# Each expert's down projection moved from one round behind its gate projection to two, with three buffers for its input

## The chip, the cores and the metric

The kernel runs on 8 cores of one Trainium2 chip. Every core runs the same program on 2 of the 16 sequences and exchanges nothing with the others. The metric is the device time in microseconds of the slowest core. The engines are called PE (matrix products), DVE (vector), ACT (activations), POOL (GpSimd) and SP (which issues every DMA).

## What is computed

A layer of gated attention and a mixture of experts on layer-normed tokens, both added to the input. Cut to what matters:

```python
x = tokens                                  # 16 x 512 x 256
xn = layernorm(x)
# attention: 16 heads, keys of 16, values of 64
sim = l2norm(q) @ l2norm(k).T;  attn = relu(sim) ** 2
agg = attn @ l2norm(v)
a = tanh(|agg|) * agg / |agg| * tanh(silu(gates))
# experts: 16 routed (top 4 of 16 by a grouped router) and 2 shared, inner width 128
h_e = silu(xn @ gate_w[e].T) * (xn @ up_w[e].T)
ffn = sum_e combine[:, e] * (h_e @ down_w[e].T) + shared
out = x + a @ Wout + ffn
```

## The kernel before

The kernel holds all weights in SBUF. A float32 number is kept as two float16 halves, high and low, and a product of two such numbers is three float16 products summed in PSUM (high by high, low by high, high by low). The layout is transposed for the experts: the hidden values `hf` of one expert are 128 inner columns by 512 tokens.

One core does its two sequences one after the other; the code calls them batches `b`, and this text calls them the first and the second. Each batch is a run of 16 rounds (`i` = 0 to 15) and a closing part. The order of instructions on every engine is written out by hand; semaphores are the only links between engines. Round `i` on PE is:

- `gate_up(b, "g", i, wk)`: the gate product of expert `i`, 6 matmuls of 512 columns into the bank `wk`. It waits for `hf_done`, since `wk` also held the previous up product, which DVE read for `hf`.
- `down(b, i - 1)`: the down product of the previous expert, 12 matmuls of 256 columns into `acc` (lines 1637 to 1639). It waits for `h_hi` and `h_lo`, the two halves of that expert's hidden values.
- in some rounds, products for the values, queries or keys (`project_values`, `queries_keys`), partly of the next batch
- `gate_up(b, "u", i, ...)`: the up product of expert `i`, into `wk` again; it waits for `silu_done`, that is for ACT to have read the gate product
- in some rounds `head_sums`, `turn_tokens`, `router`, `combine_rows`
- `values` of two steps of the previous round (line 1613; they wait for the squared scores), then `scores` of two steps (line 1591).

The halves come about so: DVE's `hidden(b, e)` writes `hf` (line 768), ACT's `hidden_hi` copies it to float16 as `hh` (line 1325), and POOL subtracts that from `hf` to give `hl` (line 1480). On ACT `hidden_hi` is the last step of a round, behind all else of that round.

Experts 0 to 8 and 9 to 17 have different weight scales. Their down products collect in the same two banks, so DVE empties the banks once between the groups: `finish_early` (line 837) runs after the last down product of the first group, and the first one of the second group waits for it (`early_done`).

In the first batch the experts' weights are split into halves while the rounds run: ACT's `high_chunk` (lines 1288 and 1290) and DVE's `low_chunk` (lines 889 and 892), one chunk a round, and two in the rounds of `EXTRA_AT` = 8, 10, 12, 14. The second `high_chunk` of such a round waits for DVE to have finished the first chunk, and the `relu` of the next round stands behind it on ACT.

After the rounds PE does gate and up products of experts 16 and 17, a last `head_sums`, the 8 products of the attention gates, the last down products, and the output products (`output`). DVE's closing chain is: weigh the heads with rows that DMAs bring (`weigh_heads`, line 806), `weigh` and `hidden` of expert 17, `head_norms` and the steps of `head_scales`, then the products that feed the output.

Names that the steps below use: `sg` is the silu of the gate product (ACT, line 1316), `ring` holds the scores after relu (ACT, line 1303) and their squares (DVE, line 749).

Of the kernel before, what the change touches and what calls it, by code (L numbers as in the profile page):

```python
# [24 lines left out]
F16 = mybir.dt.float16  # L25
# [6 lines left out]
P = 128  # L32
# [67 lines left out]
WEIGHED = 4  # L100
NC_ = 4
RSQRT_STEPS = 11
ROUTE_STEPS = 32
# [33 lines left out]
def build_layer(nc, x, wa, w_exp, w_out, w_router, bias, ident, head_sel, row_table, tri, out):  # L137
    with ExitStack() as ctx:
        def sb(name, shape, dt=F32):
            return ctx.enter_context(nc.sbuf_tensor(name, shape, dt))  # L140
# [73 lines left out]
        v_sb = sb("v_sb", [P, NB, H * DV])  # L214
        rows_sb, mix = sb("rows_sb", [P, P]), sb("mix", [P, NB, ROWS])
        stats = sb("stats", [P, NB, 6])
# [19 lines left out]
        hf = sb("hf", [P, 2, T])  # L236
        hh, hl = sb("hh", [P, 2, T], F16), sb("hl", [P, 2, T], F16)
        comb = sb("comb", [P, NC_, T])
# [9 lines left out]
        al = [al2[:, 0, :], al2[:, 1, :], spare[0][:, 1, :], spare[1][:, 1, :]]  # L248
        an_a, an_y, an_t = sb("an_a", [P, 2, P]), sb("an_y", [P, P]), sb("an_t", [P, P])

# [90 lines left out]
        def stage(b, n):  # L341


            return (hh, hl)[n - 2][:, :, :] if b == 0 and n >= 2 else qk_st[:, n % 2, :, :]

# [202 lines left out]
        def _(dve):  # L548
# [498 lines left out]
            def body(b, last):  # L1047
# [10 lines left out]
                for i in range(ROUNDS + 1):  # L1058
# [31 lines left out]
                    if not last and i in QK_AT:  # L1090
                        and_light(lower_qk(nb, QK_AT.index(i), unit_bank))
                    if i == EARLY:
                        and_light(finish_early(b))
# [54 lines left out]
        def _(act):  # L1148
            a = nc.scalar.activation

            def turned(b, n):


                act.wait_ge(x_full, upto(b, 2, n + 1))
                act.wait_ge(r_full, upto(b, 1, 0))
                act.wait_ge(xh_done, upto(b, 1, 0))
                act.wait_ge(xl_done, upto(b, 1, 0))
                a(xf[:, :, half_cols(n)], sim[2 + n][:, :].rearrange("p (m t) -> p m t", m=KD),
                  ACT.Copy).then_inc(xf_done, 1)
# [158 lines left out]
            def hidden_hi(b, n):  # L1318

                act.wait_ge(hf_done, upto(b, EA, n + 1))  # L1320
                act.wait_ge(down_done, upto(b, EA, n - 1))
                if b == 0 and n == 0:
                    for k in range(2):
                        act.wait_ge(qk_kept[2 + k], 32)
                a(hh[:, n % 2, :], hf[:, n % 2, :], ACT.Copy).then_inc(h_hi, 1)  # L1325

# [132 lines left out]
        def _(pool):  # L1459
# [16 lines left out]
            def body(b, last):  # L1476
                for n in range(EA):
                    pool.wait_ge(h_hi, upto(b, EA, n + 1))
                    pool.wait_ge(down_done, upto(b, EA, n - 1))
                    tt(hl[:, n % 2, :], hf[:, n % 2, :], hh[:, n % 2, :], ALU.subtract).then_inc(h_lo, 1)  # L1480
                    if n in UNIT1_AT:
# [14 lines left out]
        def _(pe):  # L1496
# [144 lines left out]
            def down(b, n):  # L1641
# [7 lines left out]
                for k in range(NB):  # L1649
                    ins = by_tokens(k, hh[:, n % 2, :], hl[:, n % 2, :], down_part(n, 0), down_part(n, 1),  # L1650
                                    first=(n in (0, EARLY)), last=(n == EARLY - 1))
                    if n == E - 1 and k == 0:
                        ins.then_inc(qk_free, 32)
# [77 lines left out]
            def body(b, last):  # L1731
# [36 lines left out]
                for i in range(ROUNDS):  # L1768
# [6 lines left out]
                    gate_up(b, "g", i, wk)  # L1775
                    if i:
                        down(b, i - 1)
                    if (b and i in V1_AT) or (not last and i in QK_AT + V0_AT):
# [43 lines left out]
                gate_up(b, "g", E, turns[0])  # L1822
                down(b, E - 1)
                pe.wait_ge(relu_done, upto(b, TILES, TILES - 3))
# [4 lines left out]
                values(b, STEPS - 1)  # L1829
                gate_up(b, "g", E + 1, turns[2])  # L1830
                gate_up(b, "u", E + 1, turns[3])
                pe.wait_ge(n_done, upto(b, NP_, NP_ - 1))
# [76 lines left out]
```

## Time and profile before

| | |
|---|---|
| median of 3 runs | 377.5 us (375.15 to 377.99) |
| span of the profiled execution, slowest core (core 5) | 373.8 us |
| spans of the 8 cores in it | 369.3 to 373.8 us |
| mean granted clock of PE, per core | 0.989 to 0.995 |
| PE busy | 327.2 us (88%), 1956 matmuls |
| DVE busy | 275.7 us (74%) |
| ACT busy | 241.9 us (65%) |
| POOL busy | 70.0 us (19%) |

The profiled execution is told by its span, 373.8 us from the first to the last instruction of core 5. The median of the runs is 3.7 us above it, which is the time around the span together with the spread from one execution to the next. PE is busy for most of the span. On core 5 the first batch's rounds run from about 39 to 187 us, its closing part to about 221 us, the second batch's rounds to about 337 us, and its closing part to the end.

### The profile page before, as it was taken

How to read it: one execution, taken by the hardware profiler on the slowest of the kernel's cores; microseconds unless marked ns; L12 is line 12 of the kernel's file. 1: busy time of each engine (PE TensorE's matmuls, PEld its weight loads, DVE VectorE, ACT ScalarE, POOL GpSimd, SP SyncE). 2: the span in 40 equal slices, each digit the busy share in tenths (PEclk: the TensorE clock that was granted, in tenths of full speed). 3: DMA queues.
4: the chain of work that ended last, by engine and by line, in shares of the span. 5: the costliest groups of instructions: out<-in, count | busy, mean ns of one | idle time of the engine just before them, and what ended most of it. 6: DMA issues, size and time to landing. Idle time of an engine off the chain costs nothing. (4 is left out here: it accounts for less than half of the span.)

```text
span 373.8 us, 5890 instructions; the slowest of 8 cores (369.3 to 373.8 us)
## 1 busy us (share of the span) xinstructions
PE 327.2 (88%) x1956; PEld 159.6 (43%) x1956; DVE 275.7 (74%) x579; ACT 241.9 (65%) x365; POOL 70.0 (19%) x58
## 2 busy tenths in 40 slices
PE   0799756879999799898999689999999999999965
PEld 0455232334454344334535564444343344344544
DVE  2686999968679886976778775457657867567874
ACT  1787767787898868688838515565464464553850
POOL 0041052111215320202111001211236211212000
PEclk9999989989999999999999999999999999999999
DMA  6969986502021643100290651131143221121031
GB/s 175 289 215 278 245 303 181 190 28 58 28 72 14 147 112 81 26 33 6 59 253 32 143 115 24 17 43 30 38 46 86 38 48 29 31 75 41 2 112 59
DMA packets 18782, 35.52 MB, mean 95 GB/s; under 512 B 2880, under 2 KB 10432, under 8 KB 17344
## 3 DMA queue, kind: packets, MB, share of 16 engines
q1 hardware_dynamic: 18752, 35.15, 36.3%
q8 instruction: 16, 0.26, 0.3%
q14 instruction: 14, 0.11, 0.1%
HBM read 29.77 MB, written 5.37 MB: 94 GB/s over the span
## 5 line engine op out<-in xcount | busy, mean ns | idle before, releaser
L749 DVE TENSOR_TENSOR ring<-ring 128x1024 f32<-128x1024 f32 x48 | 61.6, 1282 | 42.4 <-ACT ring L1303 42.2
L1480 POOL TENSOR_TENSOR hl<-hf,hh 128x512 f16<-128x512 f32 x36 | 44.9, 1246 | 250.9 <-ACT hh L1325 250.9
L1303 ACT ACTIVATE ring<-sim_pair 128x1024 f32<-128x1024 f32 x64 | 65.1, 1017 | 9.3 <-issue 3.5
L1509 PE MATMUL wk<-xh,slots 128*128 128x512 f16 x260 | 68.8, 388 | 1.4 <-ACT sg L1316 0.8
L1613 PE MATMUL av<-ring,v_sb 128*64 128x512 f32 x256 | 62.2, 605 | 5.6 <-DVE ring L749 5.5
L1325 ACT ACTIVATE hh<-hf 128x512 f16<-128x512 f32 x36 | 22.5, 626 | 55.2 <-DVE hf L768 55.2
L1637 PE MATMUL acc<-slots,hh 128*128 128x256 f16 x144 | 39.5, 274 | 9.7 <-POOL hl L1480 5.4
L1639 PE MATMUL acc<-slots,hl 128*128 128x256 f16 x144 | 39.7, 276 | 0.0
L1638 PE MATMUL acc<-slots,hh 128*128 128x256 f16 x144 | 39.7, 275 | 0.0
L1509 PE MATMUL wk<-xl,slots 128*128 128x512 f16 x130 | 39.4, 385 | 0.0
L1509 PEld LDWEIGHTS wk<-xh,slots 128*128 128x128 f16 x260 | 23.2, 99 | 33.7 <-issue 11.2
L768 DVE SCALAR_TENSOR_TENSOR hf<-wk,up_scale,sg 128x512 f32<-128x512 f32 x31 | 23.2, 749 | 14.7 <-issue 8.0
L1316 ACT ACTIVATE sg<-wk,inv_m 128x512 f32<-128x512 f32 x34 | 23.4, 688 | 10.4 <-PE wk L1509 9.8
L1613 PEld LDWEIGHTS av<-ring,v_sb 128*64 128x64 f32 x256 | 15.4, 136 | 33.3 <-issue 22.2
L1637 PEld LDWEIGHTS acc<-slots,hh 128*128 128x128 f16 x144 | 14.1, 98 | 20.6 <-issue 17.6
L757 DVE TENSOR_TENSOR sg<-sg,comb 128x512 f32<-128x512 f32 x32 | 22.8, 711 | 0.0
L1591 PE MATMUL sim_pair<-qt,kt 64*128 64x512 f16 x128 | 19.9, 381 | 2.7 <-DMA kt<-qk_rows 1.8
L1509 PEld LDWEIGHTS wk<-xl,slots 128*128 128x128 f16 x130 | 12.9, 99 | 16.0 <-issue 1.1
L1473 POOL TENSOR_TENSOR v_sb<-v_sb,vn_y 128x512 f32<-128x512 f32 x12 | 19.1, 1617 | 2.3 <-DVE vn_y L671 2.3
L892 DVE SCALAR_TENSOR_TENSOR slots<-slots,scale 128x256 f16<-128x256 f32 (+2 forms) x21 | 18.5, 879 | 1.3 <-ACT slots L1290 1.3
L889 DVE SCALAR_TENSOR_TENSOR slots<-slots,scale 128x512 f16<-128x512 f32 x18 | 14.1, 784 | 5.9 <-ACT slots L1290 5.8
L1288 ACT ACTIVATE slots<-slots,scale 128x512 f16<-128x512 f32 x18 | 12.9, 717 | 8.1 <-DVE slots L892 6.3
(286 smaller groups left out, 567.6 us busy)
## 6 DMA issues: line engine op xcount, KB each, us to landing
comb<-comb_rows SPq DMA_DIRECT2D x32, 256.0 KB, 4.9
slots<-w_exp SPq DMA_DIRECT2D x6, 1152.0 KB, 15.7
comb<-head_rows SPq DMA_DIRECT2D x28, 128.0 KB, 3.5
qk_rows<-qk_st SPq DMA_DIRECT2D x12, 256.0 KB, 3.5
raw_wa<-wa SPq DMA_DIRECT2D x2, 1024.0 KB, 9.2
qt<-qk_rows SPq DMA_DIRECT2D x2, 1024.0 KB, 7.2
kt<-qk_rows SPq DMA_DIRECT2D x2, 1024.0 KB, 8.9
x_sb<-x SPq DMA_DIRECT2D x2, 512.0 KB, 9.7
```

Of the source, the lines that this page charges most:

```text
L749: tt(tiles, tiles, tiles, ALU.mult).then_inc(square_done, 2)
L757: tt(sg[:, e % 2, :], sg[:, e % 2, :], comb[:, r % NC_, :], ALU.mult).then_inc(sgc_done, 1)
L768: v.scalar_tensor_tensor(out=hf[:, e % 2, :], in0=up[:, :], scalar=up_scale[:, part_of(e):part_of(e) + 1], in1=sg[:, e % 2, :], op0=ALU.mu ...
L1303: a(ring[:, 2 * s % NR_:2 * s % NR_ + 2, :], sim_pair[s % 2][:, :, :], ACT.Relu).then_inc(relu_done, 2)
L1316: a(sg[:, e % 2, :], g[:, :], ACT.Silu, scale=inv_m[:, part_of(e):part_of(e) + 1]).then_inc(silu_done, 1)
L1325: a(hh[:, n % 2, :], hf[:, n % 2, :], ACT.Copy).then_inc(h_hi, 1)
L1480: tt(hl[:, n % 2, :], hf[:, n % 2, :], hh[:, n % 2, :], ALU.subtract).then_inc(h_lo, 1)
L1509: ins = mm(dst, w[k], xx[k], start=first and i == 0, stop=last and i == n - 1)
L1613: ins = mm(av[64 * half:64 * half + 64, :], v_sb[:, j, h * DV:(h + 1) * DV], ring[:, (2 * s + half) % NR_, :], start=(j == 0), stop=(j == ...
L1637: mm(bank, high[:, rows], w_high, start=begins, stop=False, skip_group_check=True)
L1638: mm(bank, high[:, rows], w_low, start=False, stop=False, skip_group_check=True)
L1639: return mm(bank, low[:, rows], w_high, start=False, stop=ends, skip_group_check=True)
```

## The change

`down(b, i - 1)` of round `i` becomes `down(b, i - 2)`. Round 1 has no down product any more, `down(b, 14)` stands where `down(b, 15)` stood in the closing part, and `down(b, 15)` goes between the gate and the up product of expert 17. The buffers `hh` and `hl` get a third slot, and ACT and POOL may run one expert further ahead of the down product. `finish_early` moves from round 9 to round 10. To make room in SBUF, `rows_sb` (the combine table on its way to DRAM) and `an_y`, `an_t` (scratch of the head scales) become parts of `xf`, the float32 tokens; the copy into `xf` gets one more wait, for `combine_kept`.

```diff
+NH_ = 3
+DOWN_LAG = 2
...
-        hh, hl = sb("hh", [P, 2, T], F16), sb("hl", [P, 2, T], F16)
+        hh, hl = sb("hh", [P, NH_, T], F16), sb("hl", [P, NH_, T], F16)
...
-        an_a, an_y, an_t = sb("an_a", [P, 2, P]), sb("an_y", [P, P]), sb("an_t", [P, P])
+        an_a = sb("an_a", [P, 2, P])
+        rows_sb, an_y, an_t = (xf[:, 1, n * P:(n + 1) * P] for n in range(3))
...
-                    if i == EARLY:
+                    if i == EARLY + DOWN_LAG - 1:
                         and_light(finish_early(b))
...
+                act.wait_ge(combine_kept, upto(b, 16 * NB, 0))
                 a(xf[:, :, half_cols(n)], sim[2 + n][:, :].rearrange("p (m t) -> p m t", m=KD),
...
-                act.wait_ge(down_done, upto(b, EA, n - 1))
+                act.wait_ge(down_done, upto(b, EA, n + 1 - NH_))
...
-                a(hh[:, n % 2, :], hf[:, n % 2, :], ACT.Copy).then_inc(h_hi, 1)
+                a(hh[:, n % NH_, :], hf[:, n % 2, :], ACT.Copy).then_inc(h_hi, 1)
...
-                    pool.wait_ge(down_done, upto(b, EA, n - 1))
-                    tt(hl[:, n % 2, :], hf[:, n % 2, :], hh[:, n % 2, :], ALU.subtract).then_inc(h_lo, 1)
+                    pool.wait_ge(down_done, upto(b, EA, n + 1 - NH_))
+                    tt(hl[:, n % NH_, :], hf[:, n % 2, :], hh[:, n % NH_, :], ALU.subtract).then_inc(h_lo, 1)
...
-                    if n == E - 1 and k == 0:
+                    if n == E - DOWN_LAG and k == 0:
                         ins.then_inc(qk_free, 32)
...
-                    if i:
-                        down(b, i - 1)
+                    if i >= DOWN_LAG:
+                        down(b, i - DOWN_LAG)
...
                 gate_up(b, "g", E, turns[0])
-                down(b, E - 1)
+                down(b, E - 2)
...
                 gate_up(b, "g", E + 1, turns[2])
+                down(b, E - 1)
                 gate_up(b, "u", E + 1, turns[3])
```

On PE, round 1 of a batch, from the gate product to the values (`wk` is the bank of gate and up products, `acc` that of down products, `sim_pair0` here that of the projected values). Before:

```order
L1509 MATMUL wk<-xh,slots 128x512 [waits hf_done]
...
L1637 MATMUL acc0<-slots,hh 128x256 [waits y_done,h_lo,h_hi]
...
L1509 MATMUL sim_pair0<-wa_h,xh 128x512 [waits relu_done]
...
L1509 MATMUL wk<-xh,slots 128x512 [waits silu_done]
...
L1613 MATMUL av<-ring,v_sb 64x512 [waits agg_done,vn_done,square_done]
```

The same place now, on to the down product of round 2:

```order
L1513 MATMUL wk<-xh,slots 128x512 [waits hf_done]
...
L1513 MATMUL sim_pair0<-wa_h,xh 128x512 [waits relu_done]
...
L1513 MATMUL wk<-xh,slots 128x512 [waits silu_done]
...
L1617 MATMUL av<-ring,v_sb 64x512 [waits agg_done,vn_done,square_done]
...
L1641 MATMUL acc0<-slots,hh 128x256 [waits y_done,h_lo,h_hi]
```

The first down product has moved behind this round's values and the next gate product.

On PE, the closing part of a batch, from the values of the last steps to the first attention gate (`slots` are the experts' weights, `sq_a` the squares for `head_sums`). Before:

```order
L1613 MATMUL av<-ring,v_sb 64x512 [waits act_square_done]
L1613 MATMUL av<-ring,v_sb 64x512
L1509 MATMUL sim_pair0<-xh,slots 128x512 [waits lo_done]
L1509 MATMUL sim_pair0<-xh,slots 128x512 x3
L1509 MATMUL sim_pair0<-xl,slots 128x512 x2
L1509 MATMUL sim_pair1<-xh,slots 128x512 [waits lo_done]
L1509 MATMUL sim_pair1<-xh,slots 128x512 x3
L1509 MATMUL sim_pair1<-xl,slots 128x512 x2
L1621 MATMUL sim_pair1<-sq_a,pair_rows 32x128 [waits agg_sq_done,n_done]
```

Now:

```order
L1513 MATMUL sim_pair0<-xh,slots 128x512 [waits lo_done]
L1513 MATMUL sim_pair0<-xh,slots 128x512 x3
L1513 MATMUL sim_pair0<-xl,slots 128x512 x2
L1641 MATMUL acc0<-slots,hh 128x256 [waits h_lo,h_hi]
L1642 MATMUL acc0<-slots,hh 128x256
L1643 MATMUL acc0<-slots,hl 128x256
...
L1513 MATMUL sim_pair1<-xh,slots 128x512 [waits lo_done]
L1513 MATMUL sim_pair1<-xh,slots 128x512 x3
L1513 MATMUL sim_pair1<-xl,slots 128x512 x2
L1625 MATMUL sim_pair1<-sq_a,pair_rows 32x128 [waits agg_sq_done,n_done]
```

Twelve matmuls now stand ahead of the up product of expert 17 and the last `head_sums`.

On DVE, rounds 9 and 10 of the first batch (`y_sb<-acc` is `finish_early`, `slots<-slots` is `low_chunk`, `an_a<-an_a,qn_a` begins the head scales). Before:

```order
L837 SCALAR_TENSOR_TENSOR y_sb<-acc,out_scale,y_sb 128x512 x2
L889 SCALAR_TENSOR_TENSOR slots<-slots,scale 128x512
L892 SCALAR_TENSOR_TENSOR slots<-slots,scale 128x256
L749 TENSOR_TENSOR ring<-ring 128x1024
...
L623 SCALAR_TENSOR_TENSOR qk_st<-sim_pair,qk_st 128x512
L889 SCALAR_TENSOR_TENSOR slots<-slots,scale 128x512
L892 SCALAR_TENSOR_TENSOR slots<-slots,scale 128x256
L790 SCALAR_TENSOR_TENSOR an_a<-an_a,qn_a 128x128 x2
```

Now:

```order
L892 SCALAR_TENSOR_TENSOR slots<-slots,scale 128x512
L895 SCALAR_TENSOR_TENSOR slots<-slots,scale 128x256
L752 TENSOR_TENSOR ring<-ring 128x1024
...
L626 SCALAR_TENSOR_TENSOR qk_st<-sim_pair,qk_st 128x512
L840 SCALAR_TENSOR_TENSOR y_sb<-acc,out_scale,y_sb 128x512 x2
L892 SCALAR_TENSOR_TENSOR slots<-slots,scale 128x512
L895 SCALAR_TENSOR_TENSOR slots<-slots,scale 128x256
L793 SCALAR_TENSOR_TENSOR an_a<-an_a,qn_a 128x128 x2
```

`finish_early` has moved ahead of the `low_chunk` of round 10, a round with two chunks.

## Rows read from the trace of the kernel before

**Rows 1.** The page's costliest groups: busy us, mean ns, idle before and releaser.

```profile
L1637 PE MATMUL acc<-slots,hh 128*128 128x256 f16 x144 | 39.5, 274 | 9.7 <-POOL hl L1480 5.4
```

**Rows 2.** Waits of PE from 240 to 340 us: us in total, times, longest.

```profile
PE acc L1637 <- POOL hl L1480: 1.0, 4, 0.4
```

**Rows 3.** Busy time by stretch: PE, PEld, DVE, ACT, POOL, PE's granted clock, DMA.

```profile
44.00:75.40 31.40, 21.59 (x110) 9.29 (x108) 30.97 (x82) 21.97 (x32) 9.43 (x7) 0.95 0.70 226
...
240.00:325.00 85.00, 83.47 (x495) 36.18 (x494) 57.88 (x88) 46.00 (x63) 20.82 (x16) 1.00 0.26 44
```

**Rows 4.** Timeline, first batch, round 1: start us, duration us, engine, idle before.

```profile
48.92 0.68 ACT L1316 ACTIVATE sg<-wk,inv_m 128x512 f32<-128x512 f32 x1
49.46 0.27 PE L1637 MATMUL acc<-slots,hh 128*128 128x256 f16 x1 [3.34 <-issue]
...
55.56 1.94 PE L1613 MATMUL av<-ring,v_sb 128*64 128x512 f32 x8 [1.44 <-DVE ring L749]
```

**Rows 5.** Timeline, first batch, round 4, from down to values.

```profile
79.18 0.67 ACT L1316 ACTIVATE sg<-wk,inv_m 128x512 f32<-128x512 f32 x1
...
79.79 0.27 PE L1637 MATMUL acc<-slots,hh 128*128 128x256 f16 x1 [2.23 <-POOL hl L1480]
...
81.14 1.21 DVE L749 TENSOR_TENSOR ring<-ring 128x1024 f32<-128x1024 f32 x1
...
81.33 1.91 PE L1509 MATMUL wk<-xh,slots 128*128 128x512 f16 x4
...
84.96 1.94 PE L1613 MATMUL av<-ring,v_sb 128*64 128x512 f32 x8
```

**Rows 6.** Busy time by stretch in that round; the clock is the third number from the end.

```profile
81.30:82.30 1.00, 1.00 (x5) 0.42 (x3) 1.00 (x2) 1.00 (x2) 0.00 (x0) 0.50 0.00 0
```

**Rows 7.** Timeline, first batch, rounds 12 and 14.

```profile
150.73 0.27 PE L1637 MATMUL acc<-slots,hh 128*128 128x256 f16 x1 [0.84 <-POOL hl L1480]
...
153.98 1.16 DVE L749 TENSOR_TENSOR ring<-ring 128x1024 f32<-128x1024 f32 x1
...
169.66 0.27 PE L1637 MATMUL acc<-slots,hh 128*128 128x256 f16 x1 [1.30 <-POOL hl L1480]
...
173.91 0.75 DVE L768 SCALAR_TENSOR_TENSOR hf<-wk,up_scale,sg 128x512 f32<-128x512 f32 x1 [2.40 <-issue]
```

**Rows 8.** Timeline, first batch, round 10: POOL, DVE's chunk, ACT's second chunk, PE.

```profile
138.31 0.75 DVE L889 SCALAR_TENSOR_TENSOR slots<-slots,scale 128x512 f16<-128x512 f32 x1
...
138.87 1.20 POOL L1480 TENSOR_TENSOR hl<-hf,hh 128x512 f16<-128x512 f32 x1 [7.18 <-ACT hh L1325]
138.98 1.38 DVE L892 SCALAR_TENSOR_TENSOR slots<-slots,scale 128x256 f16<-128x256 f32 x1
...
140.45 0.72 ACT L1288 ACTIVATE slots<-slots,scale 128x512 f16<-128x512 f32 x1 [1.66 <-DVE slots L892]
...
142.53 0.61 PE L1509 MATMUL sim_pair<-wa_h,xh 128*128 128x512 f16 x2 [0.42 <-ACT ring L1303]
```

**Rows 9.** Timeline, second batch: round 1, and `finish_early` in round 9.

```profile
228.37 0.27 PE L1637 MATMUL acc<-slots,hh 128*128 128x256 f16 x1 [0.47 <-issue]
...
229.64 1.23 DVE L749 TENSOR_TENSOR ring<-ring 128x1024 f32<-128x1024 f32 x1 [0.29 <-ACT ring L1303]
229.68 0.59 PE L1509 MATMUL sim_pair<-wa_h,xh 128*128 128x512 f16 x2
...
232.36 1.94 PE L1613 MATMUL av<-ring,v_sb 128*64 128x512 f32 x8
...
290.90 1.40 DVE L837 SCALAR_TENSOR_TENSOR y_sb<-acc,out_scale,y_sb 128x512 f32<-128x512 f32 x2
```

**Rows 10.** Timeline, second batch, closing part: expert 17's up product and DVE's chain.

```profile
340.82 0.59 PE L1509 MATMUL sim_pair<-xl,slots 128*128 128x512 f16 x2
...
341.70 0.69 DVE L806 TENSOR_TENSOR agg<-agg,comb 128x512 f32<-128x512 f32 x1 [2.24 <-DMA comb<-head_rows]
...
343.69 0.75 DVE L768 SCALAR_TENSOR_TENSOR hf<-sim_pair,up_scale,sg 128x512 f32<-128x512 f32 x1
```

More of the change, by code:

```diff
@@ L214, in build_layer @@
         v_sb = sb("v_sb", [P, NB, H * DV])
-        rows_sb, mix = sb("rows_sb", [P, P]), sb("mix", [P, NB, ROWS])
+        mix = sb("mix", [P, NB, ROWS])
         stats = sb("stats", [P, NB, 6])
@@ L341, in stage @@
         def stage(b, n):
-            return (hh, hl)[n - 2][:, :, :] if b == 0 and n >= 2 else qk_st[:, n % 2, :, :]
+            return (hh, hl)[n - 2][:, 0:2, :] if b == 0 and n >= 2 else qk_st[:, n % 2, :, :]
         def squares(b, s):
@@ L1649, in down @@
                 for k in range(NB):
-                    ins = by_tokens(k, hh[:, n % 2, :], hl[:, n % 2, :], down_part(n, 0), down_part(n, 1),
+                    ins = by_tokens(k, hh[:, n % NH_, :], hl[:, n % NH_, :], down_part(n, 0), down_part(n, 1),
                                     first=(n in (0, EARLY)), last=(n == EARLY - 1))
-                    if n == E - 1 and k == 0:
+                    if n == E - DOWN_LAG and k == 0:
                         ins.then_inc(qk_free, 32)
```

## The prediction, written before the changed kernel ran

> **What bounds the kernel now.** I read the busy shares first, then PE's waits, then each place where PE waits ahead of a down product, on all engines. PE is busy 88% of the span, so what it does or waits for sets the time in most stretches. The page's group for the down product shows what the change aims at: PE stood idle 9.7 us ahead of the down products that read `hh` [rows 1]. The reader should not take that as the gain, because it is a sum over stretches with different limits. In the second batch from 240 to 325 us PE is busy 83.47 of 85 us and DVE 57.88 [rows 3]: there PE is the limit and what it stops waiting for is won. In the first batch from 44.0 to 75.4 us DVE is busy 30.97 of 31.4 us and PE only 21.59 [rows 3]: there DVE is the limit, and PE may wait or not. The idle time of the first batch is in few places: 3.34 us in round 1 [rows 4], 2.23 in round 4 [rows 5], 0.84 in round 12 and 1.30 in round 14 [rows 7]. The second batch has 0.47 in round 1 [rows 9] and four waits of 1.0 us in all later [rows 2]. These make 9.2 of the 9.7 us; the other 0.5 is in smaller pieces of the first batch.
>
> **First batch, round 1: no gain.** The down product goes, and the up product then waits for the silu instead, which ends at 48.92 + 0.68 = 49.60 [rows 4]. It could start near 49.65, but the next products of this round, the values at 55.56, waited 1.44 us for DVE's squares [rows 4], and DVE has no room in this stretch [rows 3]. The 3.34 us and the 1.31 us of the missing down product (228.37 to 229.68 is one down product at full clock [rows 9]) both vanish into DVE's limit. Value 0; bounds 0 and -0.5, since DVE had 31.40 - 30.97 = 0.43 us to spare.
>
> **First batch, round 4: -2.2 us.** The gate product ended 2.23 us ahead of 79.79, at 77.56 [rows 5]. Then down product 2, ready since the round before, runs to 78.9, and the up product waits for the silu, which ends at 79.18 + 0.67 = 79.85 [rows 5]. So the up product starts at 79.9, not at 81.33: the wait for POOL is half replaced by one for ACT, and 1.4 us are won. There is more, from the clock. In the old trace, after PE had stood idle for 2.23 us and worked on for about 1 us, its granted clock was 0.50, the lower level of 1.2 GHz, and PE was busy all of 81.3 to 82.3 [rows 6]. Four matmuls of that up product took 1.91 us [rows 5], and the values began at 84.96. PE will now stand idle for only about 1.0 us there. If the clock stays up, the six matmuls end near 81.2, and the values are limited by DVE's squares, 81.14 + 1.21 = 82.35 [rows 5]: that is 84.96 - 82.4 = 2.5 us. If it still falls, the gain is about 1.3. I take 2.2, nearer to the former, since the idle time is more than halved. DVE and ACT both follow PE here with pauses of their own behind, so I let this carry on.
>
> **First batch, small ones: -0.3 us** of the 0.5 us left over above, the value for the piece that stands in round 10, bounds 0 and -0.5.
>
> **First batch, round 10: +0.9 us, a cost.** `finish_early` takes 1.40 us for its two instructions [rows 9] and now stands on DVE ahead of round 10's `low_chunk`. That chunk is waited for: DVE's second part of it ran from 138.98 to 140.36, and ACT's second chunk began at 140.45 after waiting 1.66 us for it; ACT's relu stands behind, and PE waited for that relu until 142.53 [rows 8]. So a delay of DVE there reaches PE in full. Round 9, from which it goes, has one chunk only, and no one waited for DVE there; nothing comes back. The delay isn't the whole 1.40: the old 1.38 us of DVE's L892 are mostly time in which POOL's subtraction ran, 138.87 to 140.07 [rows 8], and DVE ended 0.29 us after it. Now `finish_early` starts where the chunk started, at 138.3, and fills that time to 139.7; the chunk's two parts follow, are held until 140.07, and take 0.75 and about 0.45, so they end near 141.25. 141.25 - 140.36 = 0.9. Bounds: +0.3, if `low_chunk` isn't held by POOL at all any more, and +1.9, if `finish_early` were held by POOL as L892 was.
>
> The Trainium skill has a rule on that (SBUF — State Buffer, "SBUF: two separate sides"): a vector instruction with both inputs in SBUF can't run beside a GpSimd one that reads SBUF, and the second to come waits until the first has finished. `low_chunk` has two SBUF inputs and `finish_early` only one, the other being PSUM. By that rule the cost is 0.9, and without it 1.4. The trace agrees, with 1.38 us for L892 beside POOL [rows 8] and 1.40 for two `finish_early` instructions together [rows 9].
>
> **First batch, round 12: no gain.** 0.84 us of idle time go, but the values of that round start right when DVE's squares end, 153.98 + 1.16 = 155.14 [rows 7], and DVE comes to them without a pause. Bounds 0 and -0.84.
>
> **First batch, round 14: -1.1 us.** DVE stood idle 2.40 us ahead of the next `hf`, waiting for PE's up product [rows 7], so PE is the limit. 1.30 us go; ACT, which was busy nearly all that round, lets through about 1.1. Bounds -0.6 and -1.3.
>
> **Second batch, round 1: -1.4 us.** 0.47 us of idle time and one down product of 1.31 us leave the round, 1.78 in all. The values (232.36) then meet DVE's second squares, which end at 229.64 + 1.23 = 230.87 [rows 9]: 232.36 - 230.95 = 1.4. From there PE is the limit [rows 3], so this lasts to the end of the rounds. Bounds -1.0 and -1.8.
>
> **Second batch, later waits: -1.0 us** [rows 2], bounds -0.7 and -1.0. `finish_early` in round 10 costs nothing here: no chunks are split in this batch, and DVE is busy only 57.88 of 85 us [rows 3]. If the cover is gone, it costs up to its 1.40 us; I hold 0.3 for the range.
>
> **Closing parts: 0.** The down product that left round 1 comes back here, 1.31 us ahead of the up product of expert 17, in both batches. In the second batch that up product ended near 341.4, and DVE's `hidden` took it only at 343.69, because DVE had waited 2.24 us for a DMA of head rows and had work to do behind that [rows 10]. 341.4 + 1.3 = 342.7 is still 1.0 us ahead. If all that precedes is earlier by the same amount, the margin stays. `head_sums` has a like margin. The gates that follow are later on PE by 1.3 us, but the output products wait for ACT and DVE anyway. The first batch closes in the same order. The cost is what comes if the DMA lands earlier than now relative to PE: from 1.0 us on, up to 0.3 us a batch, and at most 1.3 if DVE didn't wait at all.
>
> **Edits with one answer, all 0.** The third buffers only relax waits. `rows_sb`, `an_y` and `an_t` lie in `xf` at times when its tokens have been read. The new wait for `combine_kept` comes in round 4 of the first batch for a store issued in round 1. SP and POOL issue the same things in the same order; `qk_free`, which releases the loads of the next queries and keys, fires at the same place.
>
> **Sum.** First batch 0 - 2.2 - 0.3 + 0.9 + 0 - 1.1 = -2.7; second batch -1.4 - 1.0 = -2.4; together -5.1 us. On the profiled execution that is 373.8 to 368.7 us of span; the median of the runs lies 3.7 us above the span, so 377.5 - 5.1 = 372.4 us, or -1.35%. From the bounds: best -0.5 - 2.5 - 0.5 + 0.3 - 0.84 - 1.3 - 1.8 - 1.0 = -8.1, or 369.4; worst 0 - 1.3 + 1.9 - 0.6 - 1.0 - 0.7 + 0.3 + 0.6 = -0.8, or 376.7. About 1% is what a measurement of this kernel can tell from no change, 3.8 us here.
>
> **Rivals.**
>
> *The waits come back elsewhere (chance 0.30).* In the first batch DVE and ACT are nearly as busy as PE, and a pause that goes from PE could return one round later as a wait for squares or relu. For it: rounds 1 and 12, where I count nothing for just that reason. Against it: DVE had 2.40 us of idle time to give in round 14 [rows 7], and the second batch has room on both. Then only the second batch's 2.4 us come, and the first batch's 2.2 + 0.3 + 1.1 less 0.9 shrink to about 0: 377.5 - 2.4 = 375.1 us.
>
> *The change doesn't shorten PE's path at all (0.06).* The closing part takes the whole down product back, 1.31 us in each batch: 377.5 - 5.1 + 2.6 = 375.0, and with the waits back as well 377.5. It decides if the DMA of head rows lands early; against it stands the 2.24 us wait [rows 10].
>
> *Slower: PE's clock falls in the thinner first rounds (0.06).* Round 1 of the first batch has 1.31 us less for PE to do, in the stretch in which it is busiest with waiting: 21.59 of 31.4 us busy, with a granted clock of 0.95 [rows 3]. The clock did fall to 0.50 behind a pause [rows 6]. If it stood at the lower level for all of that stretch, PE would need 2 x (21.59 - 1.31) = 40.6 us for what has 31.4: +9.2 us, so 377.5 - 5.1 + 9.2 = 381.6 us. It begins to cost where PE needs more than DVE does, at a mean clock below 20.3 / 31.4 = 0.65. Against it: 0.95 now.
>
> **How the numbers follow.** My forecast, 372.4 us, has a chance of 0.58, with its own range from 369.6 to 374.5. Within 8 in 10 I must take in most of the first rival: 369.6 to 376.4 leaves out its far end, half of the second rival and the slower case. Faster by over 1% (below 373.7): 0.52 from the forecast's case and 0.02 from the rest, 0.54. Slower by over 1%: 0.05. Within 1%: 0.41.
>
> **What the changed profile would show.** The wait of PE for `hl` ahead of the down product gone from the list of waits. In round 4 of the first batch an up product that waits for ACT's silu for about 1 us, at full clock, and values some 2.2 us earlier. In round 10 ACT's second chunk waiting about 2.5 us for DVE, not 1.66, and PE waiting over 1 us for relu, not 0.42. Round 1 of the second batch shorter by 1.4 us. In the closing parts DVE still waiting for the head rows, not for PE. Wrong would make me above all a clock that falls in other places than before, a first batch whose end (last output product) isn't 2.7 us earlier, or a `hidden` of expert 17 that waits for PE.

## The result, and the profile after

The changed kernel takes 370.99 us (median of 4 runs, 369.37 to 372.28) against 376.79 us of the kernel before (median of 4 runs, 375.15 to 377.99). The ratio is 0.985, with a 95% interval from 0.981 to 0.988. The forecast was 372.4 us. The same kernel in a later comparison gave 0.985 again [0.983, 0.987]. In some executions of every kernel one die runs at a lower clock and the time is some per cent longer; all ratios, and the mean spans below, are from executions without that.

First the page's groups. Columns are as in [rows 1]; L1641 to L1643 are the three matmuls of the down product, L1513 the gate and up products, and L1617 below the values.

```profile
L1513 PE MATMUL wk<-xh,slots 128*128 128x512 f16 x260 | 67.7, 383 | 6.2 <-ACT sg L1320 5.5
...
L1641 PE MATMUL acc<-slots,hh 128*128 128x256 f16 x144 | 39.2, 273 | 0.0
```

The 9.7 us of idle time ahead of the down products [rows 1] are 0.0. A part has only moved: the up products now wait 5.5 us for ACT's `sg`, the silu. The page alone can't tell which of these waits cost time, so I measured the stages. For each core I took the start of each round's scores, counted from DVE's first `hf`, and then the median of the eight cores. I call these starts milestones. The end is the end of DVE's last output step. This takes out the start of the program, which differs by some 3 us from core to core. After less before (`b0` is the first batch, `b1` the second, `r4` round 4):

| reached | b0 r1 | b0 r2 | b0 r4 | b0 r10 | b0 r11 | b0 r13 | b0 r14 | b1 r0 | b1 r1 | b1 r15 | end |
|---|---|---|---|---|---|---|---|---|---|---|---|
| us | +1.74 | -0.02 | -2.35 | -2.61 | -1.98 | -1.98 | -3.44 | -3.37 | -5.03 | -6.29 | -5.19 |

So the rounds give 6.3 us, and the closing part of the second batch gives 1.1 us of that back.

**First batch, rounds 1 and 4.** The timeline of core 5 of the changed kernel (start, duration, idle before), in round 1 and then in round 4:

```profile
48.81 1.47 PE L1513 MATMUL wk<-xh,slots 128*128 128x512 f16 x4 [3.53 <-ACT sg L1320]
...
54.70 1.97 PE L1617 MATMUL av<-ring,v_sb 128*64 128x512 f32 x4 [3.14 <-DVE ring L752]
...
79.04 1.04 PE L1513 MATMUL wk<-xh,slots 128*128 128x512 f16 x4 [1.04 <-ACT sg L1320]
...
81.55 1.94 PE L1617 MATMUL av<-ring,v_sb 128*64 128x512 f32 x8 [0.25 <-DVE ring L752]
```

The same core's windows (PE's clock is the third number from the end):

```profile
49.00:59.00 10.00, 6.86 (x20) 2.10 (x18) 9.86 (x28) 5.40 (x10) 6.86 (x5) 0.51 0.63 203
...
77.70:80.90 3.20, 2.16 (x17) 1.05 (x15) 3.20 (x7) 3.11 (x4) 1.08 (x1) 1.00 0.00 0
```

In round 1 PE waits longer than before, 3.53 and 3.14 us, and after the first wait its granted clock is 0.51 for ten us, which is the lower level of 1.2 GHz. In the kernel before it was 0.83 over the same ten us of core 5 (49.9 to 59.9): it fell there too, but for a shorter time. DVE is busy 9.86 of these 10 us, and round 2 starts where it did. In round 4 four matmuls of the up product take 1.04 us at clock 1.00, not 1.91 [rows 5], and the values wait only 0.25 us for DVE's squares.

Three of the eight cores still fell to the lower level there in this profile. Core 0, which ended last, in round 4:

```profile
83.31 1.27 PE L1513 MATMUL wk<-xh,slots 128*128 128x512 f16 x4 [1.97 <-ACT sg L1320]
84.38 1.06 PE L1513 MATMUL wk<-xl,slots 128*128 128x512 f16 x2
```

Its pause is 1.97 us and not 1.04, and two matmuls then take 1.06 us. On the other two cores the pause is 2.12 and 2.85 us. The longer wait for the silu came before the slow matmuls on all three; why ACT is later there isn't shown.

**First batch, round 10** (core 5; compare [rows 8]):

```profile
134.62 1.39 DVE L840 SCALAR_TENSOR_TENSOR y_sb<-acc,out_scale,y_sb 128x512 f32<-128x512 f32 x2
135.93 0.97 DVE L892 SCALAR_TENSOR_TENSOR slots<-slots,scale 128x512 f16<-128x512 f32 x1
136.83 0.47 DVE L895 SCALAR_TENSOR_TENSOR slots<-slots,scale 128x256 f16<-128x256 f32 x1
...
135.20 1.16 POOL L1484 TENSOR_TENSOR hl<-hf,hh 128x512 f16<-128x512 f32 x1 [6.77 <-ACT hh L1329]
...
137.39 0.72 ACT L1292 ACTIVATE slots<-slots,scale 128x512 f16<-128x512 f32 x1 [2.27 <-DVE slots L895]
...
139.47 0.61 PE L1513 MATMUL sim_pair<-wa_h,xh 128*128 128x512 f16 x2 [1.04 <-ACT ring L1307]
```

`finish_early` (L840) runs its 1.39 us straight through POOL's subtraction. The chunk behind it starts at 135.93, takes 0.97 instead of 0.75 us and ends 0.54 us after POOL, which ends at 136.36; L895 then takes 0.47, not 1.38. PE's wait for the relu is 1.04, up from 0.42.

**Second batch, closing part** (core 5; compare [rows 10]): SyncE's issue of the last two head-row DMAs, DVE's chain, and later DVE's product with the gates.

```profile
327.72 1.88 SPq L450 DMA_DIRECT2D comb<-head_rows  x2
...
332.13 0.69 DVE L809 TENSOR_TENSOR agg<-agg,comb 128x512 f32<-128x512 f32 x1 [2.19 <-DMA comb<-head_rows]
...
348.29 0.69 DVE L815 TENSOR_TENSOR ring<-ring,comb 128x512 f32<-128x512 f32 x1 [0.59 <-ACT ring L1360]
```

In the kernel before the same issue stands in the trace of core 5 as

```profile
337.25 1.07 SPq L447 DMA_DIRECT2D comb<-head_rows  x2
```

In both kernels it starts 5.60 us after the last scores. It takes 1.07 us there on all eight cores, and 1.88 to 2.30 us here on seven of them. DVE takes the rows 0.1 us after they land: 10.0 to 10.3 us after the last scores on those seven cores, against 9.03 to 10.05 on the eight before (medians of the eight cores 10.15 and 9.21). What DVE then does is late by as much.

The last line's wait of 0.59 us is put down to ACT, but it isn't ACT's. ACT had made the gates of that tile at 343.46. The instruction also waits for the next head rows, and these were issued from 344.16 on and landed at 348.20, 0.09 us before it ran. In the kernel before the same wait is there on core 5, with 0.57 us, and the rows had landed 0.09 us before its end as well.

### The profile page after: what moved, and what is told of

Read it like the earlier page. It is cut to its first block and busy times, and to the rows that moved or that the text cites. A ratio compares the mean times of both kernels' runs of the same rounds, so it can differ in the third digit from the quotient of the medians.

```text
span 369.6 us, 5890 instructions; the slowest of 8 cores (364.2 to 369.6 us)
## 1 busy us (share of the span) xinstructions
PE 330.0 (89%) x1956; PEld 162.6 (44%) x1956; DVE 274.5 (74%) x579; ACT 242.0 (65%) x365; POOL 70.0 (19%) x58
## 5 line engine op out<-in xcount | busy, mean ns | idle before, releaser
L752 DVE TENSOR_TENSOR ring<-ring 128x1024 f32<-128x1024 f32 x48 | 61.6, 1284 | 41.8 <-ACT ring L1307 41.6
L1513 PE MATMUL wk<-xh,slots 128*128 128x512 f16 x260 | 67.7, 383 | 6.2 <-ACT sg L1320 5.5
L1617 PE MATMUL av<-ring,v_sb 128*64 128x512 f32 x256 | 64.2, 622 | 7.4 <-DVE ring L752 7.4
L1513 PEld LDWEIGHTS wk<-xh,slots 128*128 128x128 f16 x260 | 22.8, 98 | 38.8 <-issue 11.2
L1513 PE MATMUL wk<-xl,slots 128*128 128x512 f16 x130 | 39.3, 384 | 0.0
L1643 PE MATMUL acc<-slots,hl 128*128 128x256 f16 x144 | 39.2, 273 | 0.0
L1642 PE MATMUL acc<-slots,hh 128*128 128x256 f16 x144 | 39.2, 273 | 0.0
L1641 PE MATMUL acc<-slots,hh 128*128 128x256 f16 x144 | 39.2, 273 | 0.0
L1617 PEld LDWEIGHTS av<-ring,v_sb 128*64 128x64 f32 x256 | 15.8, 139 | 36.2 <-issue 23.5
L1513 PEld LDWEIGHTS wk<-xl,slots 128*128 128x128 f16 x130 | 12.8, 98 | 15.5 <-issue 0.3
L895 DVE SCALAR_TENSOR_TENSOR slots<-slots,scale 128x256 f16<-128x256 f32 (+2 forms) x21 | 18.5, 879 | 1.3 <-ACT slots L1294 1.3
L1313 ACT ACTIVATE ring<-ring 128x1024 f32<-128x1024 f32 x16 | 16.9, 1057 | 1.7 <-ACT ring L1307 0.4
```

What stands on the lines that cost most here:

```text
L752: tt(tiles, tiles, tiles, ALU.mult).then_inc(square_done, 2)
L1513: ins = mm(dst, w[k], xx[k], start=first and i == 0, stop=last and i == n - 1)
L1617: ins = mm(av[64 * half:64 * half + 64, :], v_sb[:, j, h * DV:(h + 1) * DV], ring[:, (2 * s + half) % NR_, :], start=(j == 0), stop=(j == ...
L1641: mm(bank, high[:, rows], w_high, start=begins, stop=False, skip_group_check=True)
L1642: mm(bank, high[:, rows], w_low, start=False, stop=False, skip_group_check=True)
L1643: return mm(bank, low[:, rows], w_high, start=False, stop=ends, skip_group_check=True)
```

## The experiments

All ran with the kernel before on the same chip. Ratios are to it. "Mean core" is the mean span of all eight cores over the runs, in us, which is quieter than the time of the slowest; for the kernel before it is 370.7 to 371.6 us.

**Buffers alone.**

```diff
-DOWN_LAG = 2
+DOWN_LAG = 1
```

with the down products of the closing part in the order of the kernel before.

> Three buffers, the small tables in the tokens' room and finish_early in round 9 as before, but the down product one round behind its gate again. My theory: the whole gain comes from where the down product stands, so this one gives the time of the kernel before, 376.8 us (within 0.5). Rival: the buffers themselves relieve ACT's copy and POOL's subtraction, which wait for the down product's release; then part of the 5.8 us would show here, 1 us or more.

Measured: ratio 0.999 [0.996, 1.001], mean core 370.9 against 371.2. The buffers and the moved tables give nothing that can be measured.

**Two buffers.**

```diff
-NH_ = 3
+NH_ = 2
```

> The changed kernel with two buffers of hh and hl in place of three. My theory: the copy to hh of expert i stands behind up product i, and down product i - 2 stands ahead of that on PE, so the buffer is always free: the time of the changed kernel, 371.0 us (within 0.5), POOL's idle time ahead of hl unchanged. Rival: the third buffer is needed for the lag, and with two the wait that was removed returns as a wait of ACT or POOL for PE: 373 us or more.

Measured: 0.984 [0.977, 0.991], mean core 366.0. The third buffer isn't needed for the lag. In the order of the program the copy to `hh` of expert i follows the up product i, and that follows down product i - 2.

**The lag in one batch alone.** `LAG_OF = (2, 1)` and `(1, 2)`, used for batch b wherever `DOWN_LAG` stood.

> The lag of two rounds in the first batch alone, one round in the second. My theory from the milestones of the two traces: the first batch gives 3.4 us (2.35 in round 4 on most cores, 1.5 in round 14, less 0.6 in round 10), so 373.4 us. My prediction's terms would give 2.7, so 374.1 us. Rival, that the first batch's pauses come back elsewhere: 376 us or more.

> The lag of two rounds in the second batch alone. My theory: 1.7 us in round 1 and 1.2 us in the later waits, less up to 1.1 us if the later landing of the head rows in the closing part belongs to the lag: 373.9 us without that cost, 375.0 us with it. If the head rows land later only by chance, the sum of this run's gain and that of the lag in the first batch alone is above the 5.8 us of the whole change.

Measured: first batch alone 0.989 [0.985, 0.993], mean core 367.9, so -3.3; second alone 0.995 [0.991, 0.999], mean core 368.75, so -2.4. By the ratios they make 4.0 and 1.8 us, together 5.8, and the whole change gave 5.8 and 5.6 in its two comparisons. By the mean core they make 5.7 us, and the whole change gave 5.2 in the comparison that has it for both kernels. The second batch's rounds gained 2.9 us, and its closing part took 39.0 us (median of the cores) where that of the first-batch-only kernel took 38.05. The slow issue is in seven cores of the second-batch-only kernel (2.05 us on core 5), and in none of the first-batch-only kernel. So it isn't chance: it goes with the lag in the second batch.

**The changed kernel again, and three changes to it.** The first is the control.

> The changed kernel once more, on the same chip and with the same runs of the kernel before as the next three. My theory: 371.0 us (ratio 0.985), with the granted clock at 0.50 for some 10 us of rounds 1 and 2 of the first batch on every core. The head rows of expert 17's part in the second batch landed 10.1 to 10.3 us after the last scores in the first profile of this kernel: if that is chance, this profile shows 9.0 to 10.0 on most cores as in the kernel before; if it belongs to the change, 10.1 to 10.3 again.

Measured: 0.985 [0.983, 0.987], mean core 365.7. DVE took the rows at 9.9 to 11.0 us on seven cores; the issue took 1.89 to 2.37 us on six. Round 4 started 2.55 us earlier than before on six cores, at 37.6 us; on cores 4 and 5 at 39.2. Windows of core 5, 20 to 24 us after its first `hf`, and of core 0 at the same place:

```profile
67.90:71.90 4.00, 4.00 (x15) 0.82 (x12) 4.00 (x8) 2.14 (x3) 1.43 (x1) 0.57 1.03 380
```

```profile
66.10:70.10 4.00, 4.00 (x28) 1.93 (x25) 4.00 (x8) 3.22 (x5) 1.44 (x1) 1.00 1.06 325
```

On core 5 the clock went down again in round 2, and on core 0 it didn't: there its one long spell in round 1 had ended, and it stayed up. Round 2's values and what follows them then limit PE on core 5, which is 1.6 us late in round 4. The same pair of cases (round 2 at 21.3 to 21.6 us, round 4 at 39.2) stands on one to three of eight cores in four of the runs below.

```diff
+                    if i == EARLY + DOWN_LAG - 1:
+                        finish_early(b)
                     hidden(b, i)
...
-                    if i == EARLY + DOWN_LAG - 1:
-                        and_light(finish_early(b))
```

> finish_early moved from behind hidden of expert 10 to ahead of it in round 10, where DVE waits 1.2 us for PE's up product. My theory: the 0.6 us that round 10 of the first batch lost comes back, so 370.4 us, and PE's wait for ACT's relu in round 10 of the first batch falls from 1.04 to about 0.4 us. Rival, that what round 10 loses is not finish_early's doing but PE coming earlier to ACT: no change, 371.0 us and the 1.04 us wait stays.

Measured: 0.986 [0.984, 0.989], mean core 366.1, no gain. The milestones show both halves. In the first batch round 11 started 0.62 us earlier, and PE's wait in round 10 is 0.42 again. In the second batch `finish_early` ran at 5.5 us after round 9's scores, where `hidden` of expert 10 had stood at 5.67; `hidden` came at 6.8, PE waited for the head norms behind it, and 0.9 us were lost in round 10.

```diff
                 gate_up(b, "g", E + 1, turns[2])
-                down(b, E - 1)
                 gate_up(b, "u", E + 1, turns[3])
...
+                down(b, E - 1)
                 down(b, E)
```

> The down product of expert 15 in the closing part moved from ahead of expert 17's up product to behind the gates, with those of 16 and 17. My theory: where the head rows land 9.0 us after the last scores, DVE's hidden of expert 17 comes 0.65 us earlier, as in the kernel before (10.38 and not 11.04 us after the last scores), where they land later it comes no earlier; the first output product waits for nothing less, so 370.3 to 371.0 us. Rival: the down product is then in the way ahead of the output products, and up to 1.3 us a batch are lost: 372 to 373.5 us.

Measured: 0.984 [0.981, 0.986], mean core 364.6; in a second run 0.982 [0.979, 0.985] and 365.1:

> The kernel with only down(15) moved behind the gates, once more, on the chip of the run beside it. My theory: ratio 0.9836 as before (0.981 to 0.986), the issue of the last head-row DMAs in the second closing part again 1.08 us on every core, and 0.6 us slower than the kernel beside it, which is the whole difference between the two. Rival: the lower time of its first run was chance, ratio 0.986 or above.

The first closing part took 40.3 and 40.5 us, not 41.1. Where DVE found the rows landed and took them at 8.4 us, `hidden` of expert 17 came at 10.4 to 10.5, and the part took 40.2 to 40.4 us; with down(15) ahead of the up product it came at 11.04 on such cores, and the part took 40.85 us or more. The expectation put the full gain at rows of 9.0 us; it takes rows at 8.4, and from 9.05 on nothing is left of it. The second closing part took 37.9 us, not 39.1, and that was more than I had expected. On all eight cores, in both runs, the issue took 1.08 us and DVE took the rows at 8.96 to 9.47:

```profile
326.56 1.07 SPq L450 DMA_DIRECT2D comb<-head_rows  x2
```

DVE's wait in the product with the gates (0.59 us above) is 0.12 us at most.

That led to the DMA queues of the closing part. The page names a queue of kind instruction, and I take its packets for fetches of the program's code. In the changed kernel (core 5, from 6.0 to 7.0 us after the last scores) it carries one packet:

```profile
q8 instruction: 1, 0.02, 5.6%
```

SyncE's second DMA is issued from 6.09 us on, and in 0.6 us where nothing disturbs it. I compare the start of the packet with it on all 40 cores of the five profiles that have the lag in the second batch and down(15) ahead of the up product, without added instructions: two of the changed kernel, two buffers, the second batch alone, and `finish_early` moved. On 31 cores the packet starts at 6.14 to 6.29, and the issue of the two DMAs takes 1.83 to 2.37 us. On eight it starts at 6.58 to 6.78, and the issue takes 1.08. One core speaks against it (core 0 with two buffers: 6.27, and 1.09 us). In the kernel before the packet comes at 8.9 to 9.4, and with down(15) moved at 8.7 to 9.3, both behind the issue. So a fetch that starts in the first 0.2 us of the issue of SyncE's second DMA goes with an issue longer by 0.8 to 1.3 us.

**Filling products.**

```diff
+                    if b == 0 and i == 1:
+                        warm_up(18)
+                    if b == 0 and i == 4:
+                        fill(6)
```

ahead of the wait for the silu, and `warm_up(14)` ahead of round 1's values; `fill` adds products with zeros into `acc`.

> 32 transposes that nobody reads, in PE's two pauses of round 1 of the first batch, and six products with zeros (into rows of an open accumulator, so nothing changes in value) in its pause of round 4. My theory: the granted clock stays near full in rounds 1 to 4 of the first batch; rounds 1 and 2 get no faster, as DVE limits them, and round 4 gives some 2 us on the cores where the clock fell there (three of eight in the first profile), so on the slowest core 369 to 371 us. Rival A: the low clock of rounds 1 and 2 costs, then also round 2 comes earlier, by 1 us or more on all cores. Rival B: the extra work stands in the way and the time is 371.5 us or more.

Measured: 0.985 [0.983, 0.987], mean core 365.5. Core 5 from 49.9 us on, rounds 1 and 2:

```profile
49.90:61.90 12.00, 7.97 (x51) 4.40 (x50) 11.86 (x36) 7.77 (x13) 7.69 (x6) 1.00 0.68 239
```

The granted clock is 1.00. Round 2 starts at 20.84 us, as in both other kernels, so here the low clock cost nothing and rival A falls. Round 4 starts at 37.6 us on all eight cores; in the changed kernel it was 37.3 to 37.6 on four, about 38.0 on one and 39.8 to 40.9 on three. Yet the time didn't fall. In this kernel the fetch came 1.4 to 2.3 us after the last scores, and the issue took 1.08 to 1.10 us on all cores.

**A moved program.**

```diff
+            for _ in range(24):
+                mm(acc[0][0:8, 0:8], id32[:, 0:8], id32[:, 0:8], start=True, stop=True)
             pe.wait_ge(wa_lo, 1)
```

> The changed kernel with 24 tiny matmuls of 8 x 8 that nobody reads, in TensorE's pause ahead of the first queries and keys; the rest word for word the same, so TensorE's later instructions stand 24 places further on in its program. My theory: in the second batch's closing part a fetch of instructions (the queue of kind instruction) begins 6.0 to 6.4 us after the last scores, inside SyncE's issue of the last two head-row DMAs, which then takes 1.9 to 2.4 us in place of 1.08, and the rows land at 9.9 to 10.9. With the program moved, the fetch begins 1 us or more earlier or later, the issue takes 1.08 us and the rows land at 9.0 to 9.6 on nearly all cores: the second closing part takes 38.1 to 38.4 us, not 39.1, and the kernel 370.0 to 370.5 us. Rival, that the late landing belongs to the down product in that place: issue and landing as in the changed kernel, 371.0 us.

Measured: the issue took 1.07 to 1.09 us and DVE took the rows at 9.0 to 9.6 on all eight cores, and the fetch started at 1.6 to 2.5 us. On core 5, with the later head rows at the end:

```profile
332.11 1.08 SPq L450 DMA_DIRECT2D comb<-head_rows  x2
...
347.57 5.70 SPq L450 DMA_DIRECT2D comb<-head_rows  x8
...
351.87 0.69 DVE L815 TENSOR_TENSOR ring<-ring,comb 128x512 f32<-128x512 f32 x1 [0.75 <-DMA comb<-head_rows]
```

The order of TensorE's closing part is unchanged, so the down product's place isn't the cause of the slow issue: where the fetch falls is. But the closing part took 38.7 us, not 38.1 to 38.4. The lines show why. The moved program has another fetch at 21.2 to 21.8 us, and there SyncE issues the head rows of the next tiles: the eight issues take 5.70 us, where they take 4.82 in the changed kernel. On seven cores the first tile's rows land late and DVE waits 0.45 to 1.01 us for them. On core 0 the fetch lengthens a later issue (1.20 us, not 0.60); DVE doesn't wait, and the part takes 37.95 us.

That gives a measure of the down product's own share. From DVE taking the rows to the end it is 28.77 us on core 0 of the kernel before, 28.77 on core 0 here, 28.78 on core 0 with the lag in the second batch alone, and 28.79 on core 4 with the filling; the latter three have down(15) ahead of the up product. So down(15) costs nothing in the second batch behind the rows. Of its 1.1 us, 0.9 are the rows taken later (median 10.15, not 9.21), and the rest is DVE's wait for the next rows. Why those land late in the changed kernel, and on core 5 in the kernel before, with no fetch beside their issue, stays open. The rival, that the down product's place makes the rows late, falls.

The total was worse than expected, 0.991 [0.988, 0.995], mean core 366.75. In the profile cores 3 and 6 were 2.9 us late in round 4. Core 3, values of rounds 1 and 2:

```profile
56.74 3.59 PE L1617 MATMUL av<-ring,v_sb 128*64 128x512 f32 x8 [2.73 <-DVE ring L752]
66.84 3.63 PE L1617 MATMUL av<-ring,v_sb 128*64 128x512 f32 x8 [1.96 <-DVE ring L752]
```

The clock was at the lower level in round 2 as well, as 3.63 us for values that take 1.94 show. From round 1's scores to round 2's it took 10.1 us there (12.39 to 22.53), not 8.4, so PE was the limit. So the thin first rounds can cost something, on some cores and in some executions. Which cores get the second fall stays open.

**Together.** The next kernel has down(15) late, `finish_early` ahead of `hidden` in the first batch alone, and the filling; the one after it the same without the filling.

> The changed kernel with down(15) behind the gates in both closing parts, finish_early ahead of hidden of expert 10 in the first batch alone (in the second it stays behind it), and the filling products in rounds 1 and 4 of the first batch. My theory, from the milestones of the runs with one of these: 0.6 us from round 10 of the first batch, 0.8 from the first closing part, 1.1 from the second, and a round 4 that is never slowed by the clock; less 0.2 for what overlaps: 371.0 - 2.3 = 368.7 us, ratio 0.979. Rival, that the pieces don't add up because the slowest core is set by the start, which differs by up to 4 us between cores: 369.5 to 370.5 us.

> The changed kernel with down(15) behind the gates in both closing parts and finish_early ahead of hidden of expert 10 in the first batch alone, without any filling products. My theory: round 10 of the first batch gives 0.6 us (start of round 11 98.4 us after the first hf, not 99.0), the first closing part up to 0.65 us on cores where the head rows land at 9.0 us, and the second takes 37.8 to 38.3 us, as its fetch of instructions begins behind the issue of the head rows: together ratio 0.981 to 0.983 to the kernel before, 1 to 1.5 us below the changed kernel. Rival, that the filled kernel of the last runs was no faster because moves of this size are lost between cores whose start and loads differ: ratio 0.985 again.

Measured: 0.985 [0.981, 0.989], mean core 365.4, and 0.984 [0.981, 0.988], mean core 364.4. Round 11 came 0.6 us closer to round 10 in both, but nothing of it shows in the time of the slowest core. The first closing part took 41.2 and 41.3 us in their profiles, since DVE took the rows at 9.0 us or later on four and five cores; so the 0.8 us that was expected of it is not there. In the profile of the first, cores 1, 4 and 5 started round 4 at 39.2 us in spite of the filling, with the clock at 0.50 in round 1 and at 0.52 in round 2 (two windows of 2 us on core 5); so the filling isn't a sure cure. The rival holds. The best kernel is that with down(15) late, 0.984 and 0.982; its intervals overlap that of the changed kernel, so the difference isn't settled. In the mean core the kernel with both is 0.7 us below it (364.4 against 365.1, measured side by side), as was expected, but the slowest core doesn't show it.

## Why the prediction was right, and where it was not

The direction and the size came out (-5.8 us measured in the time, -5.2 in the milestones, -5.1 forecast). But one step failed, and the terms for the rounds were mostly too cautious, which made up for it. I go by its own steps, with the milestones of the table.

- **First batch, round 1: 0.** Measured: round 2 at -0.02. DVE's limit swallowed a longer wait, a missing product and ten us at half clock. The forecast didn't expect the last of these.
- **Round 4: -2.2.** Measured -2.33, and -2.55 in the second profile of this kernel. The mechanism is as written: the wait for ACT is 1.04 us against "about 1.0", and the clock stays up on most cores. Not seen was that the kernel before had two cases: round 4 started at 38.45 us on three cores, where the clock stayed up, and at 40.1 to 40.4 on five, where it fell. The wait was 2.2 us in both cases (2.39 on one core). Against the former the gain is only 0.9. So the prediction's reason, that the clock stays up because the idle time is halved, isn't the whole of it.
- **Small ones: -0.3.** -0.37 in round 9.
- **Round 10: +0.9.** Measured +0.63: ACT's second chunk waited 2.27, not 2.5, and PE 1.04. The Trainium skill (SBUF — State Buffer, "SBUF: two separate sides") names a vector instruction with two SBUF inputs as one that a GpSimd instruction reading SBUF can hold up. The trace agrees: the chunk with two SBUF inputs ended only after POOL had, while `finish_early`, with one input in PSUM, took 1.39 us across POOL's subtraction. The sum was 0.3 too high since both parts of the chunk were put behind POOL's end, while in the run the first overlapped it by 0.4 us.
- **Round 12: 0.** Measured 0.0.
- **Round 14: -1.1.** Measured -1.46, more than the whole 1.30 us wait and beyond the bound of -1.3. The deduction of 0.2 for ACT was wrong.
- **Second batch, round 1: -1.4.** Measured -1.66.
- **Later waits: -1.0.** Measured -1.26, beyond the bound, which was the sum of the waits itself; where the rest comes from isn't shown. `finish_early` at 0 was right in the place it has.
- **Closing parts: 0.** This is the step that failed. The prediction took the wait for the head rows as given, and gave the up product behind the down product a margin of 1.0 us ahead of it. The margin was read from core 5, whose rows came last of all eight in the second batch (10.05 us); on the four cores with rows at 9.03 to 9.05 `hidden` of expert 17 came at 11.01 to 11.04, which is just when the changed kernel's up product lets it start. In the first batch DVE took the rows at 8.4 us on four cores of the changed kernel, and `hidden` then came at 11.04 behind the up product, where 10.39 was possible. That share (0.65 us on such cores) is more than the 0.3 allowed for an early landing and less than the 1.3 at most. The median of the first closing part hid it, 41.1 us against 41.6 before, since the rows had come later there. In the second batch 1.1 us were lost. The cause isn't the down product's time: a fetch of instructions fell into the issue of the rows, and DVE took them 0.9 us later. The prediction had no term for that, and said that SP issues the same things in the same order, which holds, but not for how long they take. Moving the program alone removed it. That "the output products wait for ACT and DVE anyway" held.
- **Edits at 0.** The kernels with the buffers alone and with two buffers confirm it. Only the changed order moved the fetches, which is the step above.
- **Rival "the waits come back elsewhere".** Rounds 1 and 12 only, as the forecast had it; the first batch alone gives 3.3 to 4.0 us.
- **Rival "clock falls".** It did fall, for ten us at 0.51 in round 1, and that spell cost nothing, because DVE needed the time: with filling products the clock stayed up, and round 2 started at the same 20.84 us. A second spell in round 2 cost 1.6 us on two cores of the changed kernel's second profile, and 2.9 us on two cores with the moved program. The prediction gave the case 0.06 and priced it at a clock low through the whole stretch; what came is smaller, on few cores, and doesn't turn the sign.
- **Rival "doesn't shorten PE's path".** With the waits back as well it gives 375.1 + 2.6 = 377.7 us, not 377.5; nothing hangs on it.

The second closing part's 1.1 us were covered by six terms that were each 0.07 to 0.36 us too cautious, and so the sum came out at -5.2 against -5.1. That closeness is luck: misses of 1.4 us one way and 1.2 the other.

## What to carry to other kernels

When a product moves out of a waiting round, follow it to where it comes back, and read there what every engine does behind it, not only the one wait that looks like slack. Measure gains by milestones on all cores: the time of the slowest core hides terms of 0.6 us. Before a change in TensorE's order is blamed for a late DMA, look where the program's own fetches now fall; moving code by a few instructions is a cheap test. Look at all of the part then, as a moved program can bring its next fetch down on the next DMAs, as it did here. And where an instruction waits for two things, look at when each was ready before you take the name that the profile gives.

## What the runs showed of the hardware

A fetch of instructions that started within 0.2 us of the start of a DMA's issue on SyncE's queue went with an issue of 1.8 to 2.4 us for the two DMAs in place of 1.08, and DVE took the data about 1 us later. This was so on 31 cores of five profiles; on 8 cores the fetch started 0.3 us or more after that and the issue was not longer, and one core had the early fetch without the long issue. The moved program shows the same at the next eight DMAs, with one longer issue (1.2 to 1.7 us, not 0.6) on each of the eight cores, where a fetch started at 21.2 to 21.8 us. The queue doesn't name the engine that fetches; that the fetch moved when only TensorE's program was lengthened or reordered points to TensorE's. Where the time is spent inside the issue isn't shown.

TensorE's granted clock fell to the lower level behind waits of 3.5 us and of 1.97 us in the changed kernel and stayed up behind one of 1.04 us. But the length of the wait alone doesn't decide: in round 4 of the kernel before it was about 2.2 us on all cores, and the clock fell on five and stayed up on three, and in the second profile of the changed kernel it stayed up in round 4 behind waits of 2.6 us on cores 4 and 5. The same program fell at different places on different cores. Round 4's start differed by up to 3.6 us between cores (37.3 to 40.9), by this and by the longer waits for the silu together. The low clock of round 1 was free, with DVE busy 9.86 of 10 us; a second fall in round 2 wasn't.
